# Reordering the last group and spacing out the row sums of a Mamba-2 layer with a gated feed-forward

**Profiler page.** One profiled execution on the slowest core, in us unless ns is written; L12 is line 12 of the kernel. 1 busy time (PEld: TensorE's weight loads), 2 busy tenths in 40 slices (PEclk: granted clock), 3 DMA queues, 4 the chain that ended last, 5 costly groups with the idle time before them and its releaser, 6 DMA issues.

```text
span 1668.8 us, 36244 instructions
## 1 busy us (share of the span) xinstructions
PE 1633.8 (98%) x10848; PEld 1297.9 (78%) x10848; DVE 1272.0 (76%) x2012; ACT 973.4 (58%) x1990; POOL 495.7 (30%) x462
## 2 busy tenths in 40 slices
PE   8999999999999999999999999999999999999998
PEld 6776777777787778777877778778877787778876
DVE  5876987788778877887788778877887798863334
ACT  6555775577557755775577557745775577432221
POOL 2463432244224421442244224422342243210000
PEclk9999999999999999999999999999999999999999
DMA  4228553155215522553255224522552254022000
GB/s 168 86 84 220 152 145 88 50 137 145 87 51 141 144 83 56 141 140 82 63 138 138 79 66 138 143 72 68 141 141 68 68 148 117 1 76 76 31 19 38
DMA packets 75695, 168.08 MB, mean 101 GB/s; under 512 B 15376, under 2 KB 18064, under 8 KB 75536
## 3 DMA queue, kind: packets, MB, share of 16 engines
q1 hardware_dynamic: 75664, 167.71, 36.2%
HBM read 157.70 MB, written 9.96 MB: 100 GB/s over the span
## 4 chain that ended last, share of the span: by engine, by line
PE 75%; issue 11%; DVE 7%; ACT 3%; POOL 2%; DMA 1%; SPq 0%; DVEq 0%; POOLq 0%; ACTq 0%
PE ip L1099 49%; PE ip L1264 8%; PE yp L1209 8%; PE ip L1323 3%; PE yp L1099 3%; PE tr L1190 3%; DVE red L921 1%; PE df L1144 1%; DVE xc L764 1%; DVE acc L939 1%; POOL inv L422 1%; DVE work L873 1%; POOL work L432 1%; DVE m_sb L866 1%; ACT yt_hi L585 1%
## 5 line engine op out<-in xcount | busy, mean ns | idle before, releaser
L1099 PE MATMUL ip<-x_hi,w_hi 128*128 128x512 f32 x1264 | 513.9, 407 | 3.6 <-DVE work L831 1.2
L1099 PE MATMUL ip<-x_lo,w_hi 128*128 128x512 f32 x1264 | 501.0, 396 | 0.0
L1099 PE MATMUL ip<-x_hi,w_lo 128*128 128x512 f32 x1264 | 500.6, 396 | 0.0
L576 ACT ACTIVATE df<-cum_i,neg_cum_j 128x256 f32<-128x256 f32 (+3 forms) x1024 | 354.2, 385 | 142.1 <-DVE m_sb L866 135.7
L764 DVE SCALAR_TENSOR_TENSOR xc<-ip,prm,xc 128x510 f32<-128x510 f32 (+2 forms) x432 | 321.9, 746 | 70.6 <-ACT xc L498 59.8
L1099 PEld LDWEIGHTS ip<-x_hi,w_hi 128*128 128x128 f32 x1264 | 238.0, 188 | 69.2 <-issue 11.7
L1099 PEld LDWEIGHTS ip<-x_hi,w_lo 128*128 128x128 f32 x1264 | 238.0, 188 | 57.6
L1099 PEld LDWEIGHTS ip<-x_lo,w_hi 128*128 128x128 f32 x1264 | 238.4, 189 | 51.7
L866 DVE SCALAR_TENSOR_TENSOR m_sb<-df,g_sb 128x320 f32<-128x320 f32 x512 | 242.3, 484 | 40.5 <-ACT df L576 30.4
L357 POOL TENSOR_TENSOR w_lo<-w_raw,w_hi 128x1024 fp32r<-128x1024 f32 x71 | 156.0, 2197 | 329.7 <-ACT w_hi L477 329.7
L1264 PE MATMUL ip<-wo_hi,yt_hi 128*128 128x512 f32 x512 | 205.4, 409 | 15.5 <-DVE yt_lo L880 15.0
(11 more groups left out here) (113 smaller groups left out, 1896.6 us busy)
## 6 DMA issues: line engine op xcount, KB each, us to landing
cum_i<-cum_scratch SPq DMA_DIRECT2D x512, 160.0 KB, 3.1
w_raw<-in_pack SPq DMA_DIRECT2D x64, 514.5 KB, 4.2
wo_raw<-out_pack SPq DMA_DIRECT2D x64, 257.0 KB, 2.7
w_raw<-gu_pack SPq DMA_DIRECT2D x11, 512.0 KB, 3.6
g_scratch<-work SPq DMA_DIRECT2D x8, 640.0 KB, 3.5
g_sb<-g_scratch SPq DMA_DIRECT2D x8, 640.0 KB, 4.9
w_raw<-bc_pack SPq DMA_DIRECT2D x8, 517.0 KB, 4.9
wo_raw<-down_pack SPq DMA_DIRECT2D x11, 256.0 KB, 2.7
```

The lines of the kernel that those rows point to most:

```text
L576: last = act.activation(df[:, u % 2, cols], cum_i[:, q, h, half, cols], ACT.Exp, bias=neg_cum_j[:, 4 * q + c, head])
L1099: last = pe.matmul(bank, r(w[:, par, at:at + P]), r(x), start=(n == 0), stop=(n == 3 * KC - 1))
```

**Old kernel.**

| what | value |
|---|---|
| median of 3 runs | 1670.5 us (1669.74 to 1671.09) |
| the profiled execution: time, span | 1670.56 us, 1668.8 us |
| TensorE (PE) busy | 1633.8 us, 98% of the span |
| VectorE (DVE) busy | 1272.0 us, 76% |
| ScalarE (ACT) busy | 973.4 us, 58% |
| GpSimd (POOL) busy | 495.7 us, 30% |
| granted TensorE clock, mean | 0.998 |

**Reference program.**

```python
zxbcdt = hidden_states @ in_proj_w.T                  # 1024 rows, 512 -> 18560
gate, xBC, dt = ...                                   # 8192, 10240, 128
xBC = silu(conv4(xBC) + conv_b)                       # x, B, C
...                                                   # scan by chunks, heads of 64
y = y + D * x
y = y * silu(gate)
yg = y.reshape(b, l, G, GROUP_SIZE)                   # G = 8, GROUP_SIZE = 1024
var = mean(yg * yg, axis=-1, keepdims=True)
y = (yg * rsqrt(var + EPS)).reshape(b, l, DIN) * norm_w
attn = y @ out_proj_w.T                               # 8192 -> 512
x = layernorm(x + attn)
x = layernorm(x + ((x @ gate_w.T) * (x @ up_w.T)) @ down_w.T)   # 1376 wide
```

**Patch.** In all groups but the last, the row sums of two tiles are taken together: `red` holds two tiles, TensorE adds both at the start of the second half of the odd tile, and the mean, the inverse root and the accumulation follow in pairs. The exponentials of the next block move from the ends of tiles 1 and 2 of the burst to those of tiles 2 and 4, and the scores that go with the second and third of them from tiles 2 and 3 to tiles 3 and 5.

In the last group, the transposes of the last block come ahead of its second gate unit, with the scores ahead of the gate. The projection takes the first halves of tiles 0 and 1 first, whose casts and remainders are made while the last block is still being formed, and then the second halves. The split of the first two feed-forward weights moves from before the burst's tiles to tile 1 (ScalarE) and tile 2 (VectorE).

The diff, without most of its context lines and the renamed uses of `red`:

```diff
...
         scan_ones = sq[:, 0:L // P, :].rearrange("p a b -> p (a b)")
-        red = sb("red", [P, P])
+        red = sb("red", [P, 2, P])
         mask = sb("mask", [P, 2, SC])
...
+        def chunk_order(final):
+
+            return (0, 2, 1, 3, *range(4, 2 * TT)) if final else tuple(range(2 * TT))
+
...
             def inverse_roots(g, final=False):
-                for t in range(TT):
-                    pool.wait_ge(ms_done, g * TT + (t + 2))
-                    pool.tensor_tensor(inv[:, t:t + 1], ms[:, t:t + 1], neg_half[:, t:t + 1],
-                                       ALU.pow).then_inc(inv_done, 1)
+                n = 1 if final else 2
+                for t in range(0, TT, n):
+                    pool.wait_ge(ms_done, g * TT + (t + n + 1))
+                    pool.tensor_tensor(inv[:, t:t + n], ms[:, t:t + n], neg_half[:, t:t + n],
+                                       ALU.pow).then_inc(inv_done, n)
                     if final:
...
-            def y_hi(g, c):
+            def y_hi(g, c, pos=None):
                 t, b0 = chunk_tile(c)
+                pos = c if pos is None else pos
                 act.wait_ge(y_mul, g * (2 * GB) + (2 * (b0 + 4) + FIRST))
-                act.wait_ge(yt_used if c % 2 == 0 else out_done, g * TT + (t + 1))
-                act.copy(r(yt_hi[:, c % 2, :, :]), y_sb[:, b0:b0 + 4, t * P:(t + 1) * P]).then_inc(yhi_done, 1)
+                act.wait_ge(yt_used if pos % 2 == 0 else out_done, g * TT + (pos // 2 + 1))
+                act.copy(r(yt_hi[:, pos % 2, :, :]), y_sb[:, b0:b0 + 4, t * P:(t + 1) * P]).then_inc(yhi_done, 1)
             def one(k, par, kk, g, ahead=2, last=False):
                 nxt = 1 - par
-                decay(k, 2, heads=(1,))
-                decay(k, 3)
+                if ahead:
+                    decay(k, 2, heads=(1,))
+                    decay(k, 3)
+                if ahead == 1:
+                    y_hi(g, 0, pos=0)
                 if ahead:
...
                     x_tap0(k + 1, 0, nxt)
-                if last:
+                if last and ahead:
                     y_hi(g, 0)
+                if ahead == 1:
+                    y_hi(g, 2, pos=1)
                 if ahead == 2:
...
                         decay(k + 1, 2, heads=(0,))
+                    if ahead == 1:
+                        decay(k + 1, 2, heads=(1,))
+                        decay(k + 1, 3)
                     gate_tanh(k + 1, 1, nxt)
-                if last:
+                if last and ahead:
                     y_hi(g, 1)
+                    square(g, 0)
+                elif last:
+                    y_hi(g, 1, pos=2)
+                    y_hi(g, 3, pos=3)
                     square(g, 0)
...
             def square(g, t):
...
             def burst(g, final=False):
-                if final:
-                    gu_hi(0, 0)
-                    gu_hi(1, 1)
                 for t in range(TT):
-                    if t + 1 < TT:
+                    if final and t == 0:
+                        square(g, 1)
+                    elif t + 1 < TT:
                         y_hi(g, 2 * t + 2)
...
                         y_hi(g, 2 * t + 3)
-                    if not final and t == 1:
+                    if final and t == 1:
+                        gu_hi(0, 0)
+                        gu_hi(1, 1)
+                    if not final and t == 2:
                         decay(g * GB + GB, 1)
-                    if not final and t == 2:
+                    if not final and t == 4:
                         decay(g * GB + GB, 2, heads=(0,))
...
-            def rest(g, c):
+            def rest(g, c, pos=None):
                 t, b0 = chunk_tile(c)
-                dve.wait_ge(yhi_done, g * (2 * TT) + (c + 1))
-                dve.tensor_tensor(r(yt_lo[:, c % 2, :, :]), y_sb[:, b0:b0 + 4, t * P:(t + 1) * P],
-                                  yt_hi[:, c % 2, :, :], ALU.subtract).then_inc(ylo_done, 1)
-
-            def one(k, par, g, ahead=True, last=False):
+                pos = c if pos is None else pos
+                dve.wait_ge(yhi_done, g * (2 * TT) + (pos + 1))
+                dve.tensor_tensor(r(yt_lo[:, pos % 2, :, :]), y_sb[:, b0:b0 + 4, t * P:(t + 1) * P],
+                                  yt_hi[:, pos % 2, :, :], ALU.subtract).then_inc(ylo_done, 1)
+
+            def one(k, par, g, ahead=True, last=False, early=False):
                 nxt = 1 - par
-                score(k, 2, 1)
-                x_times_dt(k, 0, par)
-                score(k, 3, 0)
-                x_times_dt(k, 1, par)
-                score(k, 3, 1)
                 if ahead:
+                    score(k, 2, 1)
+                    x_times_dt(k, 0, par)
+                    score(k, 3, 0)
+                    x_times_dt(k, 1, par)
+                    score(k, 3, 1)
+                    if early:
+                        rest(g, 0, pos=0)
                     for q in range(2):
...
                             x_tap(k + 1, q, s, nxt)
-                if last and not ahead:
-                    rest(g, 0)
+                        if early and q == 0:
+                            rest(g, 2, pos=1)
                 dve.wait_ge(wo_in[par], (k - par) * 8 + 16)
...
                         score(k + 1, 1, 0)
+                        if early:
+                            x_times_dt(k + 1, 0, nxt)
                         score(k + 1, 1, 1)
+                        if early:
+                            x_times_dt(k + 1, 1, nxt)
                         score(k + 1, 2, 0)
+                    if early:
+                        score(k + 1, 2, 1)
+                        score(k + 1, 3, 0)
+                        score(k + 1, 3, 1)
                     gate(k + 1, 1, nxt)
-                if last:
+                if last and ahead:
                     rest(g, 1)
+                elif last:
+                    rest(g, 1, pos=2)
+                    rest(g, 3, pos=3)
             def burst(g, final=False):
                 def sum_squares(t):
                     dve.wait_ge(sq_done, g * TT + (t + 1))
-                    dve.wait_ge(ss_done, g * TT + (t + 1))
-                    dve.tensor_reduce(red[:, :], sq[:, :, :].rearrange("p k t -> p t k"), AX.X,
+                    dve.wait_ge(ss_done, g * TT + (t + 1 if t % 2 == 0 else t))
+                    dve.tensor_reduce(red[:, t % 2, :], sq[:, :, :].rearrange("p k t -> p t k"), AX.X,
                                       ALU.add).then_inc(red_done, 1)
-                sum_squares(0)
-                if final:
-                    gu_lo(0, 0)
-                    gu_lo(1, 1)
-                for t in range(TT):
-                    if t + 1 < TT:
-                        rest(g, 2 * t + 2)
-                    dve.wait_ge(ss_done, g * TT + (t + 2))
-                    dve.tensor_scalar(ms[:, t:t + 1], yp[:, 0, SS + t:SS + t + 1], 1.0 / (GB * P), 4 * EPS,
-                                      ALU.mult, ALU.add).then_inc(ms_done, 1)
-                    if t + 1 < TT:
-                        rest(g, 2 * t + 3)
-                        sum_squares(t + 1)
-                    dve.wait_ge(out_done, g * TT + (t + 2))
+                def mean_squares(t, n):
+                    dve.wait_ge(ss_done, g * TT + (t + n + 1))
+                    dve.tensor_scalar(ms[:, t:t + n], yp[:, 0, SS + t:SS + t + n], 1.0 / (GB * P), 4 * EPS,
+                                      ALU.mult, ALU.add).then_inc(ms_done, n)
+
+                def accumulate(t):
+                    if final and t == 0:
+                        dve.wait_ge(yt_used, g * TT + 3)
+                    else:
+                        dve.wait_ge(out_done, g * TT + (t + 2))
                     dve.wait_ge(inv_done, g * TT + (t + 1))
...
                                              ALU.mult, ALU.add).then_inc(out_free, 1)
+
+                sum_squares(0)
+                for t in range(TT):
+                    if final:
+                        if 0 < t < TT - 1:
+                            rest(g, 2 * t + 2)
+                        mean_squares(t, 1)
+                        if 0 < t < TT - 1:
+                            rest(g, 2 * t + 3)
+                        if t + 1 < TT:
+                            sum_squares(t + 1)
+                        accumulate(t)
+                        if t == 2:
+                            gu_lo(0, 0)
+                            gu_lo(1, 1)
+                    elif t % 2 == 0:
+                        if t > 0:
+                            accumulate(t - 1)
+                        rest(g, 2 * t + 2)
+                        sum_squares(t + 1)
+                        rest(g, 2 * t + 3)
+                    else:
+                        mean_squares(t - 1, 2)
+                        if t + 1 < TT:
+                            rest(g, 2 * t + 2)
+                        accumulate(t - 1)
+                        if t + 1 < TT:
+                            sum_squares(t + 1)
+                            rest(g, 2 * t + 3)
```

(52 more changed lines are left out.)

**Predicted.** TensorE, busy 98% of the span, was taken to bound the kernel where the change acts. Gains of 12.4 us (seven groups' waits), 2 (paired sums) and 0.7 (last group) sum to 15, so 1655.5 us, range 1651 to 1661.

**Outcome.** Run time went down by 0.74%.

| | before | after |
|---|---|---|
| median | 1670.58 us (1669.74 to 1671.09, 4 runs) | 1658.22 us (1656.59 to 1659.75, 4 runs) |
| ratio of the times | | 0.9926, 95% interval 0.9909 to 0.9944 |
| span of the profiled execution | 1668.8 us | 1657.0 us |
| TensorE busy | 1633.8 us | 1633.3 us |

The change took 12.4 us off, with the same TensorE work. TensorE's waits of after, by line (us in total, times, longest us), answer to the earlier trace rows: the wait of 15.0 us for the remainders is gone from the list. In the last group, the wait of the normalized tiles' transposes (L1298) has grown from 0.2 to 5.1 us, a wait for a row sum is new (0.7 us), and the scan's wait for its scores (L1270) is down from 2.2 to 0.7 us.

The account below looks back on a forecast made before the run.

Parts of the forecast that it names:

- The waits of the seven groups: Output projection, all groups but the last: TensorE's waits for gated-row remainders vanish with exponentials one tile later; about 12.4 us gained.
- Fewer breaks by paired sums: Row sums in pairs break the matmul stream 28 times fewer, at an estimated 0.07 us each: 2 us gained.
- The last group: Transposes ahead of a gate unit and two first halves fill TensorE's waits: 3 us gained, 2.3 given back, 0.7 net.
- the giving back: Last group's normalized tiles: nearly full VectorE, weight remainders in the third tile, first tile close behind its sums; 2.3 us lost.
- The rival: Paired sums stall TensorE 0.6 us in each of 28 pairs; 17 us eat the gain, 1672 us; chance of slower 0.04.

**Why the prediction was right, and which of its terms were wrong.**

The time was forecast at 1655.5 us in a range of 1651 to 1661, and came out at 1658.22 us. The mechanism was right: the main cause of the 12.4 us gained is that TensorE no longer waits for the remainders in the output projection of the seven groups that are not the last. With the change each of those bursts fell from 48.48 to about 46.6 us. But none of the three terms of the sum had the right size, and that the total came so near is partly luck: the first gave 2.0 us more than forecast, the other two 1.6 and some 2.5 us less.

- **The waits of the seven groups (forecast 12.4 us, gained 14.4).** With only the exponentials moved, the seven bursts fell by 2.06 us each, 14.4 us in all, and the kernel took 1657.53 us beside 1672.05. The waits themselves were 1.24 and 0.55 us a burst; taking them away gives back 0.27 us more than their length. The trace shows where this comes from. Each wait stands behind a row sum, and it is counted from the end of the sum's entry of 0.28 us. Where TensorE doesn't wait, the next matmul starts 0.14 us after the sum's start and overlaps the rest of that entry. So each wait costs 0.14 us more than it shows.
- **Which part removes them.** In the kernel before, ScalarE came to the next block's exponentials early in the burst and stood there until VectorE had formed the scores; its next cast was late, and so was the remainder that TensorE waits for. The forecast gave the gain to the later exponentials. That holds, but it is not the only way: with only the row sums in pairs, and the exponentials at their old tile, the kernel took 1657.68 us. The pairs, with the order of VectorE's work that comes with them, let VectorE reach the scores 1.7 us earlier in the burst, ScalarE's cast comes 1.7 us earlier, and the remainder is ready 0.24 us before TensorE comes to it. The two parts are two cures of one wait and do not add up: with both, the burst is 46.6 us, as with the pairs alone (46.7) or the exponentials alone (46.4).
- **Fewer breaks by paired sums (forecast 2 us, gained about 0.4).** With both parts, a burst and the blocks behind it take 163.92 us (46.61 and 117.31), with the exponentials alone 163.97 (46.42 and 117.55): 0.05 us a group. A pair of tiles takes 11.69 us with one break and twice 5.85 us with two. The forecast took a fixed cost for each break out of the 0.28 us entry of a row sum; there is hardly one.
- **The last group (forecast 0.7 us gained; it cost 1.8).** Alone it took the kernel from 1671.95 to 1673.71 us, 0.13% slower (0.04 to 0.22%). This is the term with the wrong sign. The forecast counted 3 us gained by the first normalized tile and 2.3 us given back behind it. In the trace of the last group's part alone, that tile's transposes come 2.1 us earlier, counted from the end of the seventh burst (124.74 to 122.63 us), and from there to the last tile's transposes it takes 3.9 us longer (42.32 to 46.18 us). In the whole change it is 2.6 us gained and 5.4 lost. Both waits were forecast, and they came at 2.64 us (the first normalized tile, one half tile after its sums) and 2.17 us (the weight remainders of 2.35 us in the third tile). What the giving back left out is what stands behind such a wait: for some 8 matmuls TensorE runs at the lower of its two clock levels (granted 0.53, so about 1.2 of 2.4 GHz), 0.43 us from start to start instead of 0.23. From the first normalized tile's transposes to the second's it took 8.0 us where it had been 6.4, and from the third's to the fourth's 8.0 us as well: 1.6 us each, 3.2 us in all, in the profiled execution of the whole change. With the last group's part alone only the first of the two waits had such a stretch behind it. The kernel before had one as well, 7 matmuls behind the 2.07 us wait for its first tile's second half. The Trainium skill, "TensorE: Matmul & The Clock Gate", section "Wait — 56ns, not 53.3ns?", gives 426.7 ns from start to start at 512 columns for the slow state and 215.7 for the fast one; the trace agrees with the first (0.43 us), while the fast matmuls here, each with a weight load, take 0.234 us.
- **The weight split's place** is shown to be one of the two losses: with it moved into the gap where VectorE was idle, the third tile's wait and the slow stretch behind it were gone, and the last burst fell from 59.48 to 56.30 us (the kernel took 1655.66 us, 0.9902 of the kernel before). That the other wait comes from the order of the halves is read from the trace (the reduction of 2.00 us, the accumulation and the normalization stand between the tile's sum and its transposes) and was not tried apart.
- **The rival, that paired sums would stall TensorE by holding each accumulation back,** did not come about: no burst of the seven has an idle time of TensorE.

The sum, term by term, on the traces of before and after: seven bursts 13.1 us and six stretches of blocks 1.4 us gained, 0.1 at the start, 2.1 ahead of the last burst, 4.9 lost in it: 11.8 us, the difference of the spans.

**What to carry to other kernels.**

A wait of the engine that bounds the kernel can often be ended at more than one link of the chain that makes it; parts that end the same wait don't add up, so price them together, and test each alone before you keep both. When work is moved to where an engine is nearly full, most of its duration can come back as a wait (here 2.17 us of 2.35), and on TensorE a wait of over 2 us can cost up to 1.6 us more in the slow stretch behind it. Look for the engine's own idle gap first, and see what runs beside it there.

**What the runs showed of the hardware.**

- The clock fell behind waits of 2.07 to 2.73 us, but not each time. In the last groups of the eight profiles, all seven waits of 2.62 to 2.73 us had matmuls at the slow pace behind them, of the eight waits of 2.07 to 2.21 us five, and the one wait of 1.77 us had none. The last scan, behind the same 2.2 us wait, took 4.08 and 4.06 us in two kernels' profiles and 2.41 in two others. In the last group's part alone, the first tile's 2.63 us wait was followed by 8 slow matmuls and the third tile's 2.17 us by none. That this makes the medians of such kernels uncertain by some 2 us is likely but not shown: with the exponentials alone moved, two runs took 1655.25 and 1655.85 us at a mean granted clock of 0.999 and 0.998, and two 1659.21 us at 0.997.
- With the weight split moved into VectorE's idle gap, VectorE's two subtractions for it and GpSimd's two gating products held each other up: VectorE's took 3.45 us where they take 2.35 alone, and GpSimd's 4.34 where they take 2.54. One by one they took turns: VectorE's first ended at 1406.03 us, GpSimd's first at 1407.18, VectorE's second at 1408.26 and GpSimd's second at 1409.41. From the first start to the last end it was 4.60 us, not much less than the 4.89 us that the four take alone, added up. The Trainium skill, "GPSIMD Engine Reference", section "Specifications", has GpSimd share its memory interfaces with VectorE, with contention where a VectorE instruction has two SBUF inputs; the trace agrees, with these numbers.
